# An expert layer and an adapter layer: 64 tiles of two samples in place of 68, the last four with two experts each

**Profile.** How to read it: one execution, slowest core, us unless ns; L and a number is a source line. 1 busy time by engine, 2 the same in 40 slices (tenths; PEclk the granted TensorE clock), 3 DMA queues, 4 the chain that set the end, 5 groups by cost and what they waited for, 6 DMA issues and landing times.

```text
span 497.1 us, 19258 instructions
## 1 busy us (share of the span) xinstructions
PE 473.9 (95%) x5778; PEld 438.7 (88%) x5779; DVE 355.6 (72%) x936; ACT 373.8 (75%) x1099; POOL 358.6 (72%) x587
## 2 busy tenths in 40 slices
PE   4699999999999999999999999999999999999972
PEld 2399999999999999999999999999999999999961
DVE  6678777777777777777777777777777767666662
ACT  2588887777787778788777778877878877677651
POOL 6044787788778877788778877887778876667765
PEclk9799999999999999999999999999999999999996
DMA  4734343333343333333333333333343222222111
GB/s 117 269 83 117 93 91 105 100 95 99 102 106 105 86 99 100 98 96 103 103 88 95 99 100 99 102 86 102 97 100 79 63 55 66 64 58 55 39 44 32
DMA packets 70257, 45.84 MB, mean 92 GB/s; under 512 B 43969, under 2 KB 61778, under 8 KB 70098
## 3 DMA queue, kind: packets, MB, share of 16 engines
q1 hardware_dynamic: 69200, 45.25, 34.6%
q10 hardware_dynamic: 1026, 0.21, 0.2%
HBM read 36.51 MB, written 8.91 MB: 91 GB/s over the span
## 4 chain that ended last, share of the span: by engine, by line
PE 93%; DVE 3%; POOL 1%; issue 1%; DMA 0%; ACT 0%; POOLq 0%; DVEq 0%
PE p_h L929 13%; PE p_h L931 12%; PE p_h L930 12%; PE p_o L939 12%; PE p_o L938 12%; PE p_o L937 12%; PE p_d L948 7%; PE p_u L962 6%; PE p_t L970 3%; PE p_u L958 2%; PE p_o L1028 1%; PE p_h L872 1%; DVE W L737 1%; POOL y L475 0%; PE p_t L872 0%
## 5 line engine op out<-in xcount | busy, mean ns | idle before, releaser
L929 PE MATMUL p_h<-x_hi,W 128*128 128x128 f16 x1088 | 193.8, 220 | 0.0
L930 PE MATMUL p_h<-x_lo,W 128*128 128x128 f16 x1088 | 193.6, 220 | 0.0
L931 PE MATMUL p_h<-x_hi,W 128*128 128x128 f16 x1088 | 193.6, 220 | 0.0
L589 ACT ACTIVATE h<-p_h,bi_tile 128x128 f32<-128x128 f32 x544 | 152.6, 362 | 0.6 <-PE p_h L931 0.6
L938 PE MATMUL p_o<-W,h_hi 128*128 x544 | 148.3, 273 | 0.0
L939 PE MATMUL p_o<-W,h_lo 128*128 x544 | 148.3, 273 | 0.0
L937 PE MATMUL p_o<-W,h_hi 128*128 x544 | 148.3, 273 | 0.0
L492 POOL TENSOR_TENSOR rs<-mv,neg_half 128x1 f32<-128x1 f32 x68 | 59.7, 878 | 74.2 <-DVE mv L808 74.2
L929 PEld LDWEIGHTS p_h<-x_hi,W 128*128 x1088 | 107.0, 98 | 5.2 <-issue 3.8
L930 PEld LDWEIGHTS p_h<-x_lo,W 128*128 x1088 | 106.9, 98 | 2.1
L931 PEld LDWEIGHTS p_h<-x_hi,W 128*128 x1088 | 106.9, 98 | 0.0
(11 more groups left out here) (155 smaller groups left out, 814.3 us busy)
## 6 DMA issues: line engine op xcount, KB each, us to landing
stage<-in_w SPq DMA_DIRECT2D x56, 256.0 KB, 2.7
x_nat<-in_x SPq DMA_DIRECT2D x136, 64.0 KB, 2.1
out<-y SPq DMA_DIRECT2D x136, 64.0 KB, 2.0
x_T<-in_xT SPq DMA_DIRECT2D x134, 64.0 KB, 2.2
W<-in_w SPq DMA_DIRECT2D x8, 256.0 KB, 4.6
g_t<-in_gamma SPq DMA_DIRECT2D x1, 1024.0 KB, 7.8
W<-in_expert_W SPq DMA_DIRECT2D x2, 128.0 KB, 3.0
upT<-in_up_W SPq DMA_DIRECT2D x2, 64.0 KB, 2.7
```

Of the source, the lines that this page charges most:

```text
L589: ins = nc.scalar.activation(h[:, c, :], p_h[parity][:, c, :], ACT.Gelu, bias=bi_tile[:, parity, c:c + 1], scale=1.0 / (XS * WS))
L929: mm(p_h[parity][:, c, :], hi, x_hi[:, parity, k, :], start=(k == 0), stop=False)
L930: mm(p_h[parity][:, c, :], hi, x_lo[:, parity, k, :], start=False, stop=False)
L931: ins = mm(p_h[parity][:, c, :], lo, x_hi[:, parity, k, :], start=False, stop=(k == KD - 1))
```

**Starting point.**

- time, median of 3: 499.2 us (499.18 to 499.23)
- the profiled execution's own time: 498.85 us
- its span: 497.1 us
- TensorE (PE) busy: 473.9 us, 95%, 5778 matmuls
- TensorE weight loads (PEld): 438.7 us, 88%
- ScalarE (ACT) busy: 373.8 us, 75%
- GpSimd (POOL) busy: 358.6 us, 72%
- VectorE (DVE) busy: 355.6 us, 72%
- chain of work that ended last: PE 93%, DVE 3%, POOL 1%, issue 1%
- granted TensorE clock, mean: 0.983

**Reference program.**

```python
# layer 0, per sample: expert e = itok_B_0_7[sample]; Wi 256x1024, Wo 1024x256
h = gelu(x @ Wi[e] + bi[e])
r = h @ Wo[e] + bo[e] + x
y = layernorm(r, eps=1e-12) * gamma[e] + beta[e]
# layer 1, per sample: domain d = itok_B_0_15[sample]; A = 64
a = gelu(y @ down_W.T + down_b)
a = a @ expert_W[d].T + expert_b[d] + domain_emb[d]     # an invalid domain keeps a
out = layernorm(a @ up_W.T + up_b + y, eps=1e-5) * ln_gamma + ln_beta
```

**Change tried.** The number of tiles falls from 68 to 64. The first 60 tiles (PURE) hold two samples of one expert; the odd sample of each expert goes, in pairs, into the last four tiles (MIXED). A mixed tile does its first product for each half of 64 tokens with that half's weights, and its second product twice over all 128 tokens, each time with the other half's tokens set to zero in h; its gelu, split, gain and bias work is done by halves too. Its weight addresses, twice as many, are worked out one group ahead of use. The sort gets some more operations, the list of output rows is now a copy of the list of input rows, and the weight pieces are split two steps earlier (two in each of the first two steps). The steps after the last weight piece are no longer in a loop.

```diff
-TILES = B // 2 + E0 // 2
+TILES = B // 2
+MIXED = E0 // 2
+PURE = TILES - MIXED
+EARLY = 2
...
+        def chunks(i, weights):
+            if isinstance(i, int) and i < EARLY:
+                return [(2 * i + q, (2 * i + q, 1, 2 * i + q)) for q in range(2)]
+            return [(i + EARLY, weights)] if weights else []
+
+        def mixed(i):
+            return isinstance(i, int) and PURE <= i < TILES
+
+        def tokens(i):
+            return [(n, HALF[n]) for n in range(2)] if mixed(i) else [(0, slice(0, P))]
+
+        def h_parts(i, parity):
+            if not mixed(i):
+                return h_hi[:, parity, :, :], h_lo[:, parity, :, :]
+            if parity:
+                return h_hi, h_lo
+            flat = stage[:, :, :].rearrange("p a b -> p (a b)").bitcast(f16)
+            return [flat[:, u * 2 * KI * P:(u + 1) * 2 * KI * P].rearrange("p (n c q) -> p n c q", n=2, c=KI)
+                    for u in range(2)]
...
-                    pool.tensor_tensor(yg[:, 1 - parity, :], z1[:, :], g_t[:, bass.ds(e_third * D, D)], ALU.mult)\
-                        .then_inc(yg_done, 1)
+                    if mixed(i - 3):
+                        first_e, second_e = experts(i - 3, e_third)
+                        pool.tensor_tensor(yg[HALF[0], 1 - parity, :], z1[HALF[0], :],
+                                           g_t[HALF[0], bass.ds(first_e * D, D)], ALU.mult).then_inc(yg_half, 1)
+                        pool.wait_ge(yg_half, i - 2 - PURE)
+                        pool.tensor_tensor(yg[HALF[1], 1 - parity, :], z1[HALF[1], :],
+                                           g_t[HALF[1], bass.ds(second_e * D, D)], ALU.mult).then_inc(yg_done, 1)
+                        pool.wait_ge(yg_done, i - 2)
...
                 for c in range(half * KI // 2, (half + 1) * KI // 2):
-                    ins = nc.scalar.activation(h[:, c, :], p_h[parity][:, c, :], ACT.Gelu,
-                                               bias=bi_tile[:, parity, c:c + 1], scale=1.0 / (XS * WS))
+                    for n, mine in tokens(i):
+                        ins = nc.scalar.activation(h[:, c, mine], p_h[parity][:, c, mine], ACT.Gelu,
+                                                   bias=bi_tile[:, parity, n, c:c + 1], scale=1.0 / (XS * WS))
...
+            link(v.scalar_tensor_tensor(excess[:, :], two_pairs[:, :], -2.0, p_u[:, 0:E0], ALU.mult, ALU.add))
+            link(v.tensor_tensor(cube[:, :, :], ahead[:, :, :], rows(excess[:, :], E0), ALU.mult))
+            link(v.tensor_reduce(behind[:, :], cube[:, :, :], AX.X, ALU.add))
+            link(v.tensor_reduce(all_pairs[:, :], two_pairs[:, :], AX.X, ALU.add))
+            link(v.scalar_tensor_tensor(behind[:, :], behind[:, :], all_pairs[:, 0:1], two_pairs[:, :], ALU.add,
+                                        ALU.subtract))
             dve.wait_ge(counted, 2)
+            link(v.tensor_tensor(left_over[:, :], p_o[:, 0:E0], two_pairs[:, :], ALU.is_ge))
+            link(v.tensor_tensor(left_over[:, :], left_over[:, :], behind[:, :], ALU.mult))
             link(v.tensor_tensor(where[:, :], first[:, :], p_o[:, 0:E0], ALU.add))
+            link(v.tensor_tensor(where[:, :], where[:, :], left_over[:, :], ALU.add))
...
+            def clear_others(i, parity):
+                for part in h_parts(i, parity):
+                    for n in range(2):
+                        v.memset(part[:, n, :, HALF[1 - n]], 0.0)
...
-            mm(p_u[0:1, 0:SLOTS], cols[:, 1:2], at_slot[:, :], start=True, stop=True)
-            mm(p_u[0:1, SLOTS:2 * SLOTS], cols[:, 1:2], before[:, :], start=True, stop=True)
-            mm(p_u[0:1, 2 * SLOTS:3 * SLOTS], cols[:, 0:1], at_slot[:, :], start=True, stop=True).then_inc(dst_rows, 1)
...
-            def first_product(parity, place_reg, c):
-                for k in range(KD):
-                    hi, lo = first_weights(place_reg, c, k)
-                    mm(p_h[parity][:, c, :], hi, x_hi[:, parity, k, :], start=(k == 0), stop=False)
-                    mm(p_h[parity][:, c, :], hi, x_lo[:, parity, k, :], start=False, stop=False)
-                    ins = mm(p_h[parity][:, c, :], lo, x_hi[:, parity, k, :], start=False, stop=(k == KD - 1))
+            def first_product(i, parity, places, c):
+                for n, mine in tokens(i):
+                    for k in range(KD):
+                        hi, lo = first_weights(places[n], c, k)
+                        out = p_h[parity][:, c, mine]
+                        mm(out, hi, x_hi[:, parity, k, mine], start=(k == 0), stop=False)
+                        mm(out, hi, x_lo[:, parity, k, mine], start=False, stop=False)
+                        ins = mm(out, lo, x_hi[:, parity, k, mine], start=False, stop=(k == KD - 1))
                 return ins
...
+            def second_product(i, parity, places, j):
+                h_high, h_low = h_parts(i, parity)
+                for n, place_n in enumerate(places):
+                    at = (slice(None), n, j, slice(None)) if mixed(i) else (slice(None), j, slice(None))
+                    hi, lo = second_weights(place_n, j)
+                    mm(p_o[:, 0:D], h_high[at], hi, start=False, stop=False)
+                    mm(p_o[:, 0:D], h_high[at], lo, start=False, stop=False)
+                    ins = mm(p_o[:, 0:D], h_low[at], hi, start=False, stop=(j == KI - 1 and n == len(places) - 1))
+                return ins
...
+                def places(tile, place_reg):
+                    return indices(pe, IDX_MIX + 2 * (tile - PURE), 2, PLACE_TOP) if mixed(tile) else [place_reg]
+
+                here, there = places(i, here), places(i - 1, there)
                 if exists(i):
-                    first_addresses(here, range(2))
+                    first_addresses(here, range(1 if mixed(i) else 2))
...
-                        if c in (1, 3, 5):
+                        if mixed(i) and c < KI - 1:
+                            first_addresses(here, range(c + 1, c + 2))
+                        elif not mixed(i) and c in (1, 3, 5):
                             first_addresses(here, range(c + 1, c + 3))
...
-                        if c in (2, 4):
+                        if mixed(i - 1) and c in (3, 5):
+                            second_addresses(there, range(c - 3, c - 1))
+                        elif not mixed(i - 1) and c in (2, 4):
                             second_addresses(there, range(2 * c - 4, 2 * c))
...
+                        if mixed(i - 1) and 1 <= j <= KI // 2:
+                            second_addresses(there, range(j + 3, j + 4))
```

More of the change, by code:

```diff
@@ L35 @@
 IDX_CHUNK = IDX_EXP + TILES + 2
-IDX_LEN = IDX_CHUNK + E0
+IDX_MIX = IDX_CHUNK + E0
+IDX_MIX_EXP = IDX_MIX + 2 * MIXED
+IDX_LEN = IDX_MIX_EXP + 2 * MIXED
 def build(nc, t):
@@ L80, in build @@
         r1 = sb("r1", [P, D])
-        bi_tile = sb("bi_tile", [P, 2, KI])
+        bi_tile = sb("bi_tile", [P, 2, 2, KI])
         h = sb("h", [P, KI, P])
@@ L88, in build @@
         z1 = sb("z1", [P, D])
-        gb_tile = sb("gb_tile", [P, 2 * KD])
+        gb_tile = sb("gb_tile", [P, 2, 2 * KD])
         yT = sb("yT", [P, KD, P])
@@ L127, in build @@
         at_slot = early(5, SLOTS)
-        before = early(6, SLOTS)
         ahead = early(6, E0, E0)
@@ L138, in build @@
         b_16 = h_lo[:, 0, :, :].rearrange("p c q -> p (c q)")
-        row, empty = early(6, SLOTS)[0:1], early(7, SLOTS)[0:1]
         tok_i = sb("tok_i", [P, 2], i32)
@@ L152, in build @@
         where = early(7, E0)
+        excess = early(7, E0)
+        behind = early(7, E0)
+        left_over = early(7, E0)
+        all_pairs = early(7, 1)
         placed = early(7, E0)
@@ L191, in build @@
         tile_rows = sem("tile_rows")
-        dst_rows = sem("dst_rows")
         sel_rows = sem("sel_rows")
@@ L232, in build @@
         yT_done = sem("yT_done")
+        yg_half = sem("yg_half")
         yg_done = sem("yg_done")
@@ L274, in exists, with run @@
             return not isinstance(i, int) or 0 <= i < TILES
-        def run(eng, step, unroll=4, ahead=0):
-            lead, mid = LEAD - ahead, CHUNKS - FIRST_CHUNKS - ahead
+        def run(eng, step, unroll=4, ahead=EARLY, first_looped=LEAD):
+            lead, mid = first_looped - ahead, CHUNKS - FIRST_CHUNKS - ahead
             for i in range(lead):
@@ L281, in run @@
                 step(i, i % 2, i % 4, (j % NCH, (j + FIRST_CHUNKS) // NCH, j % SLOTS_W))
[L282 to L289, removed]
-                step(i, i % 2, i % 4, False)
+            with eng.Fori(0, (mid - lead) // unroll) as n:
+                i = eng.snap(n * unroll + lead)
+                for q in range(unroll):
+                    step(i + q, q % 2, (lead + q) % 4,
+                         (q, n + (FIRST_CHUNKS + first_looped) // NCH, (first_looped + q) % SLOTS_W))
+            for i in range(mid, STEPS):
+                step(i, i % 2, i % 4, False)
+        def chunks(i, weights):
[14 more added lines that the diff above has]
+                    for u in range(2)]
```

(128 more changed lines are left out.)

**Estimate beforehand.** TensorE was taken to set the pace from about 24 us on; -26.7 + 18 (mixed tiles) + 0.2 (start) + 1.0 (end) gave -7.5 us, some -5.5 with stalls, so 493.7 us, range 488 to 499 us.

**After the run.** The kernel now needs 2.2% less time.

The changed kernel takes 488.5 us (median of 4, 487.87 to 488.80) against 499.2 us: ratio 0.9784, 95% interval 0.9771 to 0.9797. The profiled execution took 488.29 us with a span of 486.5 us. TensorE is busy 458.1 us (94%), and no other engine is over 75%.

A forecast was written before the change was run, and what follows sets the result against it.

The forecast's parts named there:

- four plain tiles fewer: On TensorE's path: four tiles fewer at 6.68 us a tile take 26.7 us off.
- second products of the mixed tiles: TensorE, mixed tiles: 24 more matmuls of 256 columns, 0.11 us apart, add 2.6 us a tile.
- first products of the mixed tiles: TensorE, mixed tiles: 96 matmuls of 64 columns for 48 of 128 add 1.9 us a tile, between nothing and 2.7.
- stalls where the mixed steps begin: Odd stalls at the start of mixed steps move the sum from -7.5 to some -5.5 us.
- start of the kernel and plain steps behind it: Start: about eight more VectorE operations add 1.5 us, three matmuls of 0.45 us leave; +0.2 us in the sum.
- end of the kernel: Draining steps: GpSimd makes two products of 0.68 us for one in each, +1.0 us.
- TensorE paces the kernel: From about 24 us on, TensorE's matmuls set the pace without idle, at 6.68 us a tile.
- the slower side: Mixed steps: TensorE's issue over 13.5 us a step, with address waits, gives about 502 us; slower had chance 0.14.
- Other engines hidden: Mixed steps: other engines have a quarter of their time free and steps are longer, so extra halves should hide.

**Why the prediction was right in its direction and forecast half of the gain.**

The main cause of the measured outcome: TensorE sets the pace up to the drain, the change takes four tiles of 6.68 us off it (26.7 us), the odd samples' double work gives 15.2 us of it back, and the start gives back another 0.8 us. With the last four tiles handled as plain ones, and all else left as changed, the kernel took 473.3 us against 488.5 us. The forecast was 493.7 us; the measured 488.5 us lies at the fast end of its range of 488 to 499 us. The bookkeeping by steps, from the two traces:

| | forecast us | measured us |
|---|---|---|
| four plain tiles fewer | -26.7 | -26.7 |
| second products of the mixed tiles, 24 more matmuls of 256 columns each | +10.4 | +9.4 (2.6, 2.6, 2.7 and 1.5) |
| first products of the mixed tiles, 96 matmuls of 64 columns for 48 of 128 | +7.6 | +1.0 (0.3, 0.3, 0.2 and 0.2) |
| stalls where the mixed steps begin | +2.0 | +4.0 (0.6, 1.1, 1.1 and 1.2) |
| start of the kernel and plain steps behind it | +0.2 | +0.8 |
| end of the kernel | +1.0 | +1.0 |
| sum | -5.5 | -10.5 (times: -10.7) |

- **TensorE paces the kernel, and a tile is worth its full step: right.** The prediction read 6.68 us a tile from matmuls without idle. The plain steps of the changed kernel are 6.67 us, but for a few of up to 6.87 us in both kernels.
- **First product in halves, the term that was mis-sized.** The prediction knew the two bounds: at half the distance for half the columns nothing is added, at the distance of 128 columns 2.7 us a tile. It chose 1.9 us, nearer to the upper one, for fear that the weight loads or the issue hold the pace. They don't: at 64 columns the matmuls start 0.029 us apart. From the first of them to the opening of the second product it takes 4.07, 4.00, 3.96 and 3.93 us in the mixed steps, against 3.73 us in a plain one. With the columns put back to 128, count and loads unchanged, the distance was 0.056 us and the kernel took 498.5 us; so the lower bound is what earned the change its size, and at the upper bound it would have earned 0.2%. The page "TensorE: Matmul & The Clock Gate" of the Trainium skill, section "Back-to-back issue gap", has N/2.4 + 2.5 ns for isolated matmuls, by which an estimate is 29 ns at 64 columns and 56 ns at 128. The trace agrees with both, here with a new weight load for each. The same section of the Trainium skill has about 81 ns at 128 columns for pairs of load and matmul; the measured 56 ns decides against that here.
- **Stalls where the mixed steps begin: the place right, the cause not named, the size too small.** The prediction had 2.0 us for them without a row behind it, and named waits for addresses only on the slower side. TensorE idles there for 0.45, 0.88, 0.99 and 1.03 us, and the steps grow by 4.0 us in all: its queue loads one or two more sets of weight places from SBUF into registers. With these loads taken together into one, earlier, the idles went away and the kernel took 485.5 us. The page "DMA: Bandwidth & Descriptors" of the Trainium skill, section "Latency and other measured facts", has about 600 ns as the floor of a `tensor_load`; the 0.6 us by which a mixed step shrank for each load removed agree.
- **Second product twice: right per step, too high in the last one.** 2.6 us was forecast and measured in the steps before the last. In its last second product the kernel before stood idle for 0.93 us for VectorE's layer norm; the longer first half covers this wait, so only 1.5 us more were needed there.
- **Other engines hidden: right.** With the second product of the mixed tiles run once, their full steps fell to 8.0 us, and TensorE still set them; ScalarE's 16 gelu instructions of 326 ns have room in 10.7 us. Only in the shorter step without a first product did TensorE then wait for ScalarE (0.62 us), which it doesn't in the changed kernel.
- **Start: too small.** The sort makes the matmuls that build the tables begin 0.59 us later (the three removed matmuls take only part of the added operations back), and step 2 is 0.53 us longer. There TensorE waits 0.41 us for VectorE's first layer norm, which starts 1.08 us later than before; the weight pieces that are split two at a time in steps 0 and 1 stand ahead of it. That last cause is read from the trace and wasn't run by itself. By tile 2 the delay is 1.0 us in the changed kernel and 0.8 to 1.5 us in the four other runs, which start in the same way, so the size of this term is loose.
- **End: the number right by luck, the mechanism wrong.** The prediction took GpSimd's two gain products in place of one to delay what follows. The operation behind them starts only 1.02 us after the second, when VectorE's statistics come. With the register loads taken together and these products still doubled, the end was 0.4 us longer than before the change, at a granted clock of 1.00: there TensorE waits for ScalarE's copies by halves (1.29 us in place of 0.81), which themselves start 0.35 us later after the last second product, behind two small GpSimd copies in place of one (0.47 us for 0.18). The other 0.5 us of the changed kernel come from nine matmuls of the adapter at a granted clock of 0.50 (2.08 us in place of 1.15). Why the clock had fallen there already is open; before the change it fell to 0.50 only behind these matmuls.
- **How the misses add up.** The first products were 6.6 us and the second products 1.0 us too high, the stalls 2.0 us and the start 0.6 us too low: 5.0 of the 5.2 us between forecast and time.

**What to carry to other kernels.**

Where two bounds of a term differ by as much as the whole expected gain, as for the 64-column matmuls here (0.029 or 0.056 us, 10 us in all), look for the row that decides between them before choosing a middle; a distance between matmuls that matches their columns at two widths (0.056 us at 128, 0.11 us at 256) is a sign that loads and issue aren't what holds it. Count register loads on the pacing engine's queue when a path is split in two: one a step was hidden here, the second and third cost 0.6 us each. Work that is done by halves of partitions or of short rows costs nearly double on ScalarE and GpSimd. That was free here behind TensorE; in the drain only what others waited for was paid, 0.4 us. Before a delay is put down to an engine's operation in the drain, look at what the next one waits for: the gain products seemed to be on the path and were not.

**What the runs showed of the hardware that was not expected.**

- Float16 matmuls of 64 columns, each with its own 128x128 weight load, start every 0.029 us at a granted clock of 1.00 (2.4 GHz), with the address operations between them.
- A second and a third register load from SBUF on TensorE's queue in a step cost about 0.6 us each; one load of eight values stood in for eight loads and cost 1.2 us in the middle of a plain step. Why it cost more than 0.6 us isn't shown.
- A GpSimd product of 64 partitions by 256 took 0.72 us, like one of 128 partitions; a ScalarE activation of 64 columns took 326 ns against 362 ns for 128.
- In the drain, behind the same work of TensorE, the nine matmuls of the adapter took 1.15 us in one trace and 2.08 us in another, at granted clocks of 1.00 and 0.50.
